# A small language-model tower on one core: token lists made on chip, half-tiles of experts, scan-based slabs and a new order

## The chip, the cores and the metric

The kernel runs on one core of a Trainium2 chip. Its engines are TensorE (PE in the profile; the loading of weights into it is PEld), VectorE (DVE), ScalarE (ACT), GpSimd (POOL) and SyncE (SP), each with its own in-order queue of instructions; data moves by DMA queues that SP and POOL start. The metric is device time in microseconds (us) of one execution.

## The reference

Token embeddings (rows of 256 values out of a table of 50257) plus a bias give h, 4 sequences of 512 tokens. Then an attention block in the manner of RWKV-7 and a mixture of experts with one expert per token:

```python
h = tok_ref(x, table, bias)                       # gather + bias
h = h + attn(layernorm(h), ...)
h = h + ffn(layernorm(h), ...)

# attn: six mixes of x and the token before; r, k, v by 256x256 weights
w = -softplus(-(w0 + tanh(xw @ w1) @ w2)) - 0.5   # decay
v = v + (v_first - v) * sigmoid(v0 + xv @ v1 @ v2)
a = sigmoid(a0 + xa @ a1 @ a2);  g = sigmoid(xg @ g1) @ g2
kk = normalised(k * k_k);  k = k * (1 + (a - 1) * k_a)
# per token and head (4 heads of 64), S is 64x64:
S = S * exp(-exp(w)) + (S @ -kk) (kk*a)^T + v k^T;  y = S @ r
y = groupnorm(y) * ln_w + ln_b + (sum(r*k*r_k)) * v
return (y * g) @ Wo

# ffn: 8 experts, top 1
gates = softmax(x @ w_red @ normalised(wg).T); idx = argmax; score = max
o = gelu(x @ W1[idx] + b1[idx]) @ W2[idx] + b2[idx]     # 256 -> 512 -> 256
return o * score
```

All of it is computed in float32.

## The kernel before, in words

The 2048 tokens are cut into 8 *slabs* of 256 (two chunks of 32 steps, for 4 sequences each). A slab goes through named steps: F (fetch from the table, layernorm, transposes, difference to the token before), P (preparation: mixes, k, r, v, the small two-layer products wup/vga/lg, decay, keys, the 32x32 matrices of a chunk in P.M), Q (the recurrence in chunk form: X0 to X3 and T0 to T3 invert a triangular matrix by doubling, W, A and S carry the state for chunk 0 and chunk 1), O (group norm, gate, `Wo`, the residual add), and R (router: second layernorm, logits, top 1, place of each token in its expert).

What sets the order is one table, `ORDER`. `turns()` walks it once per *turn*; an entry such as `P.M:1` means that in turn t the step P.M of slab t+1 is emitted. Each engine's block calls `emit(step, i)` in this one order and puts down only its own part, so every queue is in-order with the same interleaving: Q of one slab stands beside P of the next, O of the one before and so on. Waits are on semaphores named after what is ready (`yn_ok`, `kP_ok`, ...).

In the slab loop the lines that matter are these. On TensorE: P.cum (L895, L896) forms the cumulative decay in a chunk by products with the triangular constant `tri`; `by_token` L817 and L810 are the big projections; L822 decay's second layer; L860 lv; L868/L869 two first layers beside each other (64 columns each); L874/L875 the second layers of v and a; P.M is L926. On VectorE: L542 mixes, L585 to L601 the products for keys that end in `kP_ok`. On ScalarE: L418 to L422 the normalisation of keys through Ln and Exp, L386/L391/L395/L400 the activations, L446 the square, L449/L451 the group norm's Ln and Exp. On POOL: products of 128x512 (L270 to L303), the table gathers L265 and `R.put` (L309): each 4-byte token number is scattered to its place in a DRAM array `sorted_ids`, with a fill of it beforehand. On SP: normalised rows, residual and score of a slab are stored to DRAM `rows_of` (`store`, L240); after five stores the weights `W2` (4 MB) and two biases broadcast to all partitions (3 MB) are loaded.

After the last slab comes the tail. VectorE turns the counts per expert into a list of tiles (L729 to L754), POOL reads the token list back (L317), TensorE transposes it (L1160), VectorE patches it (`mine`). Then 23 tiles of 128 rows, each of one expert: gather of rows (L324), transposes (L1172), up product (L1180) with W1 at a run-time offset, +b1 (L769), gelu (L484), transposes (L1189), down (L1197), +b2 (L774), score and residual (L779), scatter to `out` (L331):

```python
for q in range(SORTED):
    turn_h(q)
    if q + 1 < SORTED:
        up_h(q + 1, e_next)
    if q + 2 < SORTED:
        up_x(q + 2)
    down_h(q, e)
```

## Time and profile before

| what | us |
|---|---|
| median of 3 runs (lowest, highest) | 582.91 (582.78, 587.66) |
| the profiled execution: time, span | 582.78, 581.0 |
| busy: TensorE, VectorE, ScalarE, POOL | 473.3, 311.7, 294.8, 206.5 |
| mean granted clock of TensorE | 0.873 |
| P.M of slabs 0 to 7 starts at | 51.6, 84.6, 126.7, 169.5, 215.3, 267.1, 310.7, 353.3 |
| last part of the recurrence ends | 421.6 |
| first tile's transposes start | 467.9 |
| 23 tiles, start to start | 4.12 each |

How to read it: every engine is busy for part of the time only, so the share tells which engine could be the bound, not that it is. The timeline of TensorE gives, for each group of matmuls, start, duration and, in brackets, the idle time ahead of it and what ended it. "issue" there means that no wait on another engine explains the gap. Matmul durations overlap a little, so distances between starts are what is to be added.

### The profile page before, as it was taken

The numbers are of one execution on the slowest core, as the hardware profiler recorded it, in microseconds if no ns is written. First come the engines' busy times: TensorE is split into PE (matmuls) and PEld (weight loads), VectorE is DVE, ScalarE is ACT, GpSimd is POOL, SyncE is SP. The second block draws the span as 40 slices with busy tenths as digits, with TensorE's granted clock in tenths as the row PEclk, the third lists the DMA queues.
The fourth block names the chain that finished last, engine by engine and source line by source line (L and its number), as shares of the span: only waits on it lengthen the run. The fifth ranks groups of instructions, "written<-read, shape, count | busy, mean of one in ns | idle before, by whom it ended". The sixth has DMA issues, their size and how long they took to land. (4 is left out here: it accounts for less than half of the span.)

```text
span 581.0 us, 19330 instructions
## 1 busy us (share of the span) xinstructions
PE 473.3 (81%) x8501; PEld 367.9 (63%) x8501; DVE 311.7 (54%) x722; ACT 294.8 (51%) x516; POOL 206.5 (36%) x180
## 2 busy tenths in 40 slices
PE   0568999989989989598998997999543069999991
PEld 0436687777778778377777776878442026767670
DVE  4439585696695686479679566441224203333331
ACT  2586755757847857385783771241242023333330
POOL 2306445245244246035235244211031224545421
PEclk9967998999988999799999996655755569999997
DMA  6260000000000003100100000101970132332310
GB/s 214 83 242 3 19 3 20 3 4 21 3 3 20 3 4 49 9 3 7 36 3 30 12 3 2 39 4 43 213 326 36 41 92 82 92 101 91 101 55 19
DMA packets 11221, 31.05 MB, mean 53 GB/s; under 512 B 2361, under 2 KB 3387, under 8 KB 10882
## 3 DMA queue, kind: packets, MB, share of 16 engines
q1 hardware_dynamic: 6850, 18.57, 9.5%
q0 software_dynamic: 4288, 11.24, 7.3%
q8 instruction: 68, 1.11, 0.9%
q14 instruction: 15, 0.12, 0.1%
HBM read 22.47 MB, written 7.34 MB: 51 GB/s over the span
## 5 line engine op out<-in xcount | busy, mean ns | idle before, releaser
L542 DVE SCALAR_TENSOR_TENSOR arena<-arena 128x256 f32<-128x256 f32 x96 | 51.5, 584 | 10.7 <-PE ps L860 10.3
L1180 PE MATMUL ps<-arena 128*128 x92 | 45.3, 615 | 0.3 <-issue 0.3
L1197 PE MATMUL ps<-arena 128*128 x184 | 43.8, 380 | 0.8 <-ACT arena L490 0.8
L331 POOL DMA_INDIRECT out<-arena x23 | 22.8, 993 | 55.9 <-DVE arena L779 55.9
L817 PE MATMUL ps<-arena 128*128 128x256 f32 x128 | 36.6, 434 | 5.5 <-issue 5.5
L810 PE MATMUL ps<-arena 128*128 128x256 f32 x128 | 37.3, 443 | 3.0 <-DVE arena L542 2.5
L769 DVE TENSOR_TENSOR arena<-ps,arena 128x512 f32<-128x512 f32 x23 | 15.9, 692 | 39.5 <-PE ps L1180 39.5
L1197 PEld LDWEIGHTS ps<-arena 128*128 128x128 f32 x184 | 33.2, 190 | 5.3 <-issue 1.5
L478 ACT COPY arena<-ps 128x256 f32<-128x256 f32 x23 | 8.6, 372 | 50.5 <-PE ps L1172 50.5
L817 PEld LDWEIGHTS ps<-arena 128*128 128x128 f32 x128 | 26.7, 218 | 11.3 <-issue 7.1
L810 PEld LDWEIGHTS ps<-arena 128*128 128x128 f32 x128 | 27.1, 221 | 8.3 <-issue 3.4
L278 POOL TENSOR_TENSOR arena<-arena 128x512 f32<-128x512 f32 x8 | 10.7, 1343 | 56.6 <-ACT arena L397 56.6
L301 POOL TENSOR_TENSOR arena<-arena 128x512 f32<-128x512 f32 x8 | 10.2, 1272 | 57.8 <-DVE arena L671 57.8
L274 POOL TENSOR_TENSOR arena<-arena 128x512 f32<-128x512 f32 x8 | 8.6, 1075 | 60.0 <-ACT arena L380 60.0
L926 PE MATMUL ps<-arena 64*32 64x64 f32 x1024 | 16.8, 230 | 12.3 <-DVE arena L601 12.3
L309 POOL DMA_INDIRECT sorted_ids<-arena x16 | 15.8, 989 | 30.3 <-DVE arena L718 27.4
L324 POOL DMA_INDIRECT arena<-rows_of,arena x23 | 22.1, 959 | 11.2 <-issue 6.7
L774 DVE TENSOR_TENSOR arena<-ps,arena 128x256 f32<-128x256 f32 x23 | 9.8, 425 | 29.9 <-PE ps L1197 29.9
L926 PEld LDWEIGHTS ps<-arena 64*32 64x32 f32 x1024 | 15.3, 113 | 15.2 <-DVE arena L601 14.9
L490 ACT COPY arena<-ps 128x512 f32<-128x512 f32 x23 | 13.5, 587 | 20.7 <-PE ps L1189 20.7
L1180 PEld LDWEIGHTS ps<-arena 128*128 128x128 f32 x92 | 16.2, 197 | 12.3 <-issue 12.3
L270 POOL TENSOR_TENSOR arena<-arena 128x512 f32<-128x512 f32 x8 | 10.2, 1277 | 28.8 <-DVE arena L553 28.8
(273 smaller groups left out, 1276.0 us busy)
## 6 DMA issues: line engine op xcount, KB each, us to landing
arena<-W SPq DMA_DIRECT2D x16, 512.0 KB, 11.2
rows_of<-arena SPq DMA_DIRECT2D x8, 513.0 KB, 6.5
arena<-b SPq DMA_DIRECT2D x1, 2048.0 KB, 21.2
arena<-W SPq DMA_DIRECT2D x4, 256.0 KB, 4.8
arena<-b SPq DMA_DIRECT2D x1, 1024.0 KB, 23.0
arena<-consts SPq DMA_DIRECT2D x1, 847.0 KB, 4.9
arena<-rows_of,arena POOLq DMA_INDIRECT x23, 3.5
out<-arena POOLq DMA_INDIRECT x23, 2.4
```

The lines of the kernel that those rows point to most:

```text
L278: P.tensor_tensor(v2nd, v2nd, vgate, ALU.mult).then_inc(s["vs_ok"], 1)
L309: pool.indirect_dma_start(out=id_at, out_offset=bass.IndirectOffsetOnAxis(ap=place[:, t:t + 1], axis=0), in_=cst["rows"][:, t:t + 1], in_o ...
L324: pool.indirect_dma_start(out=x_s[q % XB], out_offset=None, in_=rows_of[:, :], in_offset=bass.IndirectOffsetOnAxis(ap=mine[:, q:q + 1], ax ...
L331: pool.indirect_dma_start(out=out[:, :], out_offset=bass.IndirectOffsetOnAxis(ap=mine[:, q:q + 1], axis=0), in_=o_s[q % OB], in_offset=Non ...
L490: A.copy(hT[q % 2], ps[:, 4 + q % 2, :].rearrange("p (a t) -> p a t", a=HC)).then_inc(s["hT_ok"], 1)
L542: last = V.scalar_tensor_tensor(out=mix[j % 3][:, p, :], in0=xx[:, p].rearrange("p b t -> p (b t)"), scalar=mixed_by[MIXES[j]][:, p:p + 1] ...
L769: V.tensor_tensor(h_pre[q % 2], ps[:, 2 + q % 2, :], b1_sb[:, bass.ds(e * HID, HID)], ALU.add).then_inc(s["pre_ok"], 1)
L810: last = mul(pair(ps[:, bank, :], h2), w[:, kt, h2 * 128:(h2 + 1) * 128], src[:, kt, :], start=kt == 0, stop=kt == 1)
L817: last = mul(ps[:, bank, c * C:(c + 1) * C], src[:, kt, c * 128:(c + 1) * 128], w[:, kt, :], start=kt == 0, stop=kt == 1)
L926: last = mul(ps[quarter(b), bank, u * 2 * L:(u + 1) * 2 * L], chunk(src, h // 2, c)[half(hp), quarter(b)], ar[par][half(hp), h // 2, c, b, ...
L1180: last = mul(ps[:, 2 + q % 2, :], x_sT[q % 2][:, p, :], W1_sb[:, bass.ds(e * (2 * HID) + p * HID, HID)], start=p == 0, stop=p == 1)
L1197: last = mul(ps[:, 6 + q % 2, 0:C], hT[q % 2][:, m, :], W2_sb[:, bass.ds(e * (HC * C) + m * C, C)], start=m == 0, stop=m == HC - 1)
```

## The change

1. **Slab part.** The cumulative decay is made by VectorE with `tensor_tensor_scan` and a 0/1 constant `keep`. The bias w0 is added by ScalarE; the second layers of decay and a stand beside each other (P.wa), so do the two chunks of v (P.vg). v − v_first is made by VectorE out of PSUM. The embedding bias is added by VectorE. Most `tensor_tensor` with both inputs in SBUF become `scalar_tensor_tensor` with scalar 1.0. Q.W0 now waits for `yn_ok`. SP loads W2 after six stores, not five, and b1, b2 as 8 rows at the start.
2. **Token lists.** A token's place is split in row and low 7 bits (R.row), made into one-hot rows (R.hot), and TensorE multiplies them (R.tab), VectorE adds them to the table `held`. `R.put`, the fill, the DRAM array and the read-back go. Two lists are made from the table by products: E.L1 before slab 7 is routed, for full 64-row halves of slabs 0 to 6, and E.L2 for the rest.
3. **Tiles.** 20 tiles, 10 of each list, of two 64-row halves that each have an expert of their own. Half 0 takes weights at a run-time offset, half 1 from copies (`W1_mate`, `W2_mate`) that VectorE makes for every tile. Biases are added by products with a one-hot of 8 rows (`of_half`), gelu reads PSUM, and one VectorE operation finishes a tile.
4. **Order.** The table is new and has E steps for the last slab only: E.L1 to E.G4 in turn 9, the rest in turn 10.

```diff
 def turns():
-            if 0 <= turn + ahead < SLABS:
+            if 0 <= turn + ahead < SLABS and (step[0] != "E" or turn + ahead == SLABS - 1):
                 yield step, turn + ahead
...
-ORDER = """Q.S1:-1 O.sq:-1 P.lg:1 O.red:-1 Q.T2:0 P.tokb:0 O.yn:-1 P.tokk:0 R.xn:-2 Q.X3:0 P.cum:1 P.key:1 P.decay:1 P.ar:1
...
+ORDER = """E.G5:-3 F.stats:3 P.wa:1 Q.T1:0 E.G6:-3 E.G7:-3 P.g:0 O.red:-1 P.decay:1 R.xn:-2 E.G8:-3 P.cum:1 Q.X2:0 R.tab:-3
...
             sp
-            for i in range(SLABS - 3):
+            for i in range(SLABS - 2):
                 store(i)
...
             pool
-                elif step == "R.put":
-                    for t in range(i * CH, (i + 1) * CH):
-                        pool.indirect_dma_start(out=id_at, out_offset=bass.IndirectOffsetOnAxis(ap=place[:, t:t + 1], axis=0),
-                                                in_=cst["rows"][:, t:t + 1], in_offset=None).then_inc(s["ids_put"], 16)
...
             act
-                    act.wait_ge(s["wup_ps"], n)
+                elif step == "P.wa":
+                    act.wait_ge(s["wa_ps"], n)
+                    for h2 in range(2):
+                        last = A.activation(by_batch(sig_w, h2), pair(ps[:, 3, :], h2).rearrange("p (c b t) -> p c b t", c=CH, b=B), ACT.Sigmoid,
+                                            bias=head_of["w0"][:, h2:h2 + 1])
...
             dve
+                elif step == "P.cum":
+                    V.tensor_tensor_scan(sig_w, cst["keep"], sig_w, 0.0, ALU.mult, ALU.add).then_inc(s["cum_ok"], 1)
...
-                    V.tensor_tensor(k, k, t1, ALU.mult).then_inc(s["key_ok"], 1)
+                    V.scalar_tensor_tensor(out=k, in0=k, scalar=1.0, in1=t1, op0=ALU.mult, op1=ALU.mult).then_inc(s["key_ok"], 1)
...
+                elif step == "R.hot":
+                    for c in range(CH):
+                        V.tensor_scalar(hot_row[:, c, :], cst["iota128"], lohi[:, 1, c:c + 1], cst["rows"][:, i * CH + c:i * CH + c + 1], ALU.is_equal, ALU.mult)
+                        last = V.tensor_scalar(hot_lo[:, c, :], cst["iota128"], lohi[:, 0, c:c + 1], None, ALU.is_equal)
+                elif step == "R.tab":
+                    V.tensor_tensor(held, ps[:, 1, 0:128], held, ALU.add).then_inc(s["table_ok"], 1)
...
+                elif step == "E.G1":
+                    V.tensor_copy(W2_mate, W2_sb[:, bass.ds(mates[1] * (HC * C), HC * C)]).then_inc(s["w2b_ok"], 1)
+                    mates[0] = dve.value_load(owner[0][0:1, TL + 3:TL + 4], min_val=0, max_val=E - 1)
+                    V.tensor_copy(W1_mate[1], W1_sb[:, bass.ds(mates[0] * (2 * HID), 2 * HID)]).then_inc(s["w1b_ok"], 1)
+                    dve.wait_ge(s["o2_ps"], 2)
+                    V.scalar_tensor_tensor(out=o_s[1], in0=ps[:, 1, 0:C], scalar=x_s[1][:, 2 * C:2 * C + 1], in1=x_s[1][:, C:2 * C],
+                                           op0=ALU.mult, op1=ALU.add).then_inc(s["final_ok"], 1)
...
             pe
-                    for h2 in range(2):
-                        mul(pair(ps[:, 2, :], h2), sig_w[:, 0, h2 * 128:(h2 + 1) * 128], cst["tri"], start=True, stop=False)
-                        last = mul(pair(ps[:, 2, :], h2)[:, 128:256], sig_w[:, 1, h2 * 128:(h2 + 1) * 128], cst["tri"][:, 0:128], start=False, stop=True)
-                    last.then_inc(s["cum_ps"], 1)
...
+                elif step == "E.G1":
+                    pe.wait_ge(s["act_ok"], 2)
+                    for m in range(HC):
+                        last = nc.tensor.transpose(ps[:, 3, m * 128:(m + 1) * 128], h_act[1][:, m * 128:(m + 1) * 128], ident)
+                    last.then_inc(s["hT_ps"], 1)
+                    pe.wait_ge(s["xsT_ok"], 3)
+                    pe.wait_ge(s["w1b_ok"], 3)
+                    e = pe.value_load(owner[0][0:1, 2:3], min_val=0, max_val=E - 1)
+                    own[0] = e
+                    for to in range(2):
+                        mul(ps[half(to), 2, :], of_half(0, to, 2), b1_sb[0:E, :], start=True, stop=False)
+                    for p in range(2):
+                        mul(ps[half(0), 2, :], x_sT[0][:, p, half(0)], W1_sb[:, bass.ds(e * (2 * HID) + p * HID, HID)], start=False, stop=p == 1)
+                        last = mul(ps[half(1), 2, :], x_sT[0][:, p, half(1)], W1_mate[0][:, p * HID:(p + 1) * HID], start=False, stop=p == 1)
+                    last.then_inc(s["h_ps"], 1)
...
+                    pe.wait_ge(s["hT_ok"], 2)
+                    pe.wait_ge(s["w2b_ok"], 2)
+                    for to in range(2):
+                        mul(ps[half(to), 1, 0:C], of_half(0, to, 1), b2_sb[0:E, :], start=True, stop=False)
+                    for m in range(HC):
+                        mul(ps[half(0), 1, 0:C], hT[1][:, m, half(0)], W2_sb[:, bass.ds(e * (HC * C) + m * C, C)], start=False, stop=m == HC - 1)
+                        last = mul(ps[half(1), 1, 0:C], hT[1][:, m, half(1)], W2_mate[:, m * C:(m + 1) * C], start=False, stop=m == HC - 1)
...
+                elif step == "R.tab":
+                    if i == SLABS - 1:
+                        pe.wait_ge(s["final_ok"], 9)
+                    pe.wait_ge(s["hot_ok"], n)
+                    for c in range(CH):
+                        last = mul(ps[:, 1, 0:128], hot_row[:, c, :], hot_lo[:, c, :], start=c == 0, stop=c == 1)
```

What the new order does is shown at three places. A line number is that of the program it stands for; the names in brackets are the semaphores that an instruction waits for.

On TensorE before, around P.M (L926) in a turn: L810 is P.k of a later slab, L1130 the transposes of z, L1015 and L1021 are Q.A0:

```order
L810 MATMUL ps<-arena 128x256 [waits mix_ok]
L810 MATMUL ps<-arena 128x256 x3
L926 MATMUL ps<-arena 32x64 [waits kP_ok]
L926 MATMUL ps<-arena 32x64 x31
L926 MATMUL ps<-arena 32x64 [waits m_half]
L926 MATMUL ps<-arena 32x64 x15
L926 MATMUL ps<-arena 32x64 [waits m_half]
L926 MATMUL ps<-arena 32x64 x15
L1130 MATMUL ps<-arena 128x128 [waits z_ok]
L1130 MATMUL ps<-arena 128x128 x3
L907 MATMUL ps<-arena 128x2 [waits kk_ok]
L907 MATMUL ps<-arena 128x2 x3
```

On TensorE of the change, from the last step ahead of Q.W0 (L1421) to the transposes of z (L1562); L1883 is R.tab, L1321 P.g, L1313 P.vg, L1253 a transposition to token order, L1400 one of the T steps:

```order
L1883 MATMUL ps<-arena 128x128 [waits hot_ok,a_ok]
L1883 MATMUL ps<-arena 128x128
L1321 MATMUL ps<-arena 128x256 [waits g_ok,xT_ok]
L1321 MATMUL ps<-arena 128x256
L1313 MATMUL ps<-arena 128x256 [waits sig_ok]
L1313 MATMUL ps<-arena 128x256
L1253 MATMUL ps<-arena 128x128 [waits table_ok]
L1253 MATMUL ps<-arena 128x128 x3
L1400 MATMUL ps<-arena 64x32 [waits x_ok]
L1400 MATMUL ps<-arena 64x32 x15
L1421 MATMUL ps<-arena 32x64 [waits yn_ok]
L1421 MATMUL ps<-arena 32x64 x31
```

Q.W0 waits for `yn_ok`, where it had no wait on the O steps of the slab before it; the cumulative products are not there any more.

On ScalarE of the change, from O.sq (L555) on: L499 decay's sigmoid, L503 that of a, L507 t1, L517 the gate's copy, L558 and L560 the group norm's Ln and Exp:

```order
L555 ACTIVATE arena<-ps 128x512 [waits y_ps]
L499 ACT_TABLE_LOAD
L499 ACTIVATE arena<-ps,arena 128x2x4x32 [waits wa_ps]
L499 ACTIVATE arena<-ps,arena 128x2x4x32
L503 ACTIVATE arena<-ps,arena 128x256 x2
L507 ACTIVATE arena<-arena 128x256 [waits a_ok]
L507 ACTIVATE arena<-arena 128x256
L517 COPY arena<-ps 128x512 [waits g_ps]
L558 ACT_TABLE_LOAD
L558 ACTIVATE arena<-arena 128x8 [waits yvar_ok]
L560 ACT_TABLE_LOAD
L560 ACTIVATE arena<-arena 128x8 [waits lny_ok]
```

In the order before, the activations of decay and a stood elsewhere, and O.sq had the group norm's two right behind it; now seven instructions and a table load stand between them. The corresponding stretch of before is:

```order
L446 ACTIVATE arena<-ps 128x512 [waits y_ps]
L403 ACTIVATE arena<-ps 128x256 [waits lg_ps]
L449 ACT_TABLE_LOAD
L449 ACTIVATE arena<-arena 128x8 [waits yvar_ok]
L451 ACT_TABLE_LOAD
L451 ACTIVATE arena<-arena 128x8 [waits lny_ok]
```

On TensorE of the change, from the end of the first ten tiles (L1840, the last piece of tile 8's down product) to tile 10: L1883 is R.tab of slab 7, L1889 list 2, L1894 and L1899 the transposes of tiles 10 and 11, L1905 the bias of tile 10's up product:

```order
L1840 MATMUL ps<-arena 64x256
L1883 MATMUL ps<-arena 128x128 [waits hot_ok,final_ok,a_ok]
L1883 MATMUL ps<-arena 128x128
L1889 MATMUL ps<-arena 64x10 [waits listed]
L1889 MATMUL ps<-arena 64x10 x3
L1894 MATMUL ps<-arena 128x128 [waits xs_in0]
L1894 MATMUL ps<-arena 128x128
L1899 MATMUL ps<-arena 128x128 [waits xs_in1,xsT_ok]
L1899 MATMUL ps<-arena 128x128
L1902 TENSOR_LOAD arena [waits w1b_ok]
L1902 ISA x2
L1905 MATMUL ps<-arena 64x512 x2
```

Nothing stands there between the table, the list, the gather and the next tile.

## Rows read from the trace of the kernel before

**Rows 1.** The page's first section: busy time of each engine.

```profile
PE 473.3 (81%) x8501; PEld 367.9 (63%) x8501; DVE 311.7 (54%) x722; ACT 294.8 (51%) x516; POOL 206.5 (36%) x180
```

**Rows 2.** Timeline of TensorE (start, us, group, [idle before, releaser]); last row: windows, busy.

```profile
215.28 1.89 PE L926 MATMUL ps<-arena 64*32 64x64 f32 x128 [1.48 <-DVE arena L601]
239.51 3.15 PE L817 MATMUL ps<-arena 128*128 128x256 f32 x7 [5.18 <-issue]
267.07 1.89 PE L926 MATMUL ps<-arena 64*32 64x64 f32 x128 [1.50 <-DVE arena L601]
310.65 1.89 PE L926 MATMUL ps<-arena 64*32 64x64 f32 x128 [1.49 <-DVE arena L601]
353.27 3.25 PE L926 MATMUL ps<-arena 64*32 64x64 f32 x128 [3.43 <-DVE arena L601]
267.07:310.65 43.58, 41.50 (x1011) 33.45 (x1011) 33.95 (x78) 31.23 (x55) 17.95 (x14) 1.00 0.05 15
```

**Rows 3.** Timeline of TensorE, packed products and the cumulative decay.

```profile
288.21 0.43 PE L868 MATMUL ps<-arena 128*64 128x256 f32 x1
288.48 0.38 PE L868 MATMUL ps<-arena 128*64 128x256 f32 x1
288.48 0.38 PE L869 MATMUL ps<-arena 128*64 128x256 f32 x1
288.69 0.38 PE L868 MATMUL ps<-arena 128*64 128x256 f32 x1
301.01 0.70 PE L895 MATMUL ps<-arena 128*128 128x256 f32 x2
```

**Rows 4.** Timeline of POOL at the gap.

```profile
229.35 0.96 POOL L265 DMA_INDIRECT arena<-table,arena  x1 [0.30 <-issue]
243.74 1.32 POOL L274 TENSOR_TENSOR arena<-arena 128x512 f32<-128x512 f32 x1 [13.43 <-ACT arena L380]
```

**Rows 5.** Lines L587 and L589 (ns min/median/max), then timelines of POOL and ScalarE.

```profile
L587 DVE TENSOR_TENSOR arena<-arena x8: 686/1754/1759, 43.6 to 346.6; 128x512 f32<-128x512 f32 x8
L589 DVE SCALAR_TENSOR_TENSOR arena<-arena x8: 679/680/686, 44.3 to 348.3; 128x512 f32<-128x512 f32 x8
262.20 1.72 POOL L283 TENSOR_TENSOR arena<-arena 128x512 f32<-128x512 f32 x1 [0.57 <-ACT arena L407]
279.70 0.67 ACT L418 ACTIVATE arena<-ps,arena 128x512 f32<-128x512 f32 x1
298.33 1.28 ACT L449 ACT_TABLE_LOAD   x1
```

**Rows 6.** Windows, timelines of TensorE, VectorE and POOL in the tail; a DMA row.

```profile
360.00:400.00 40.00, 37.77 (x816) 32.85 (x816) 15.02 (x42) 11.57 (x21) 8.56 (x8) 0.59 0.05 16
419.33 0.63 PE L1105 MATMUL ps<-arena 32*32 32x64 f32 x10 [2.27 <-issue]
428.88 1.12 PE L1130 MATMUL ps<-arena 128*128 128x128 f32 x4 [7.27 <-POOL arena L303]
450.08 0.15 DVE L729 TENSOR_TENSOR arena<-arena 128x8 f32<-128x8 f32 x1
458.80 0.97 POOL L317 DMA_INDIRECT arena<-sorted_ids,arena  x1 [6.38 <-DMA sorted_ids<-arena]
467.87 0.66 PE L1172 MATMUL ps<-arena 128*128 128x128 f32 x2 [5.05 <-DMA arena<-rows_of,arena]
arena<-rows_of,arena POOLq DMA_INDIRECT x23, 3.5
```

**Rows 7.** Timeline of TensorE and VectorE in the tiles.

```profile
470.29 3.78 PE L1180 MATMUL ps<-arena 128*128 x4 [0.28 <-issue]
476.12 1.89 PE L1180 MATMUL ps<-arena 128*128 x4
480.24 1.89 PE L1180 MATMUL ps<-arena 128*128 x4
569.56 0.42 DVE L774 TENSOR_TENSOR arena<-ps,arena 128x256 f32<-128x256 f32 x1 [2.31 <-PE ps L1197]
```

More of the change, by code:

```diff
@@ L25 @@
 HC = HID // 128
-SORTED = TILES + E - 1
-ROWS = E * TILES + 1
+HALVES = TILES * 128 // 64
+TL = 10
 ROW = 2 * C + 1
@@ L1001, in emit @@
                         for b in range(B):
[L1002 removed]
+                            last = mul(ps[quarter(b), 4, half(h)], ar[par][half(1), h // 2, 0, b, 0:L], state[half(1), h // 2, b, :], start=False, stop=True)
                     last.then_inc(s["w_ps"], 1)
```

1568 lines of the change are left out of this document (1248 added, 320 removed).

## The prediction

> **What bounds it now.** I read the page first: TensorE is busy 473.3 of 581.0 us [rows 1], the other engines at most half. So TensorE's timeline comes next, cut at the one step that comes once a slab, P.M (L926). Its starts stand 43.58 apart in an ordinary turn (310.65 − 267.07), with 1.49 to 1.50 of idle just ahead, ended by L601, the last product that VectorE makes [rows 2]. In that turn TensorE is busy 41.50 of 43.58, so idle 2.1, two thirds of it there. One gap is no pattern: 5.18 at 239.51, in the middle of one product's pieces, with "issue" as its releaser [rows 2]; just before it a store, id scatters and table gathers come together, and POOL, its last gather issued at 229.35, starts nothing until 243.74 [rows 4]. From P.M of slab 7 (353.27) to the end of slab 7's last Q step (428.88 less the 7.27 of idle = 421.6 [rows 6]) pass 68.3 us, at a granted clock of 0.59 between 360 and 400 [rows 6]: near the lower of the two levels (1.2 GHz), with three idles near its end, one of them 2.27 at 419.33, 6.4 together. Then the tail is a relay: LN, logits, list, and a read-back of the list that POOL starts at 458.80 after waiting 6.38 for the scatter; the first gathered tile reaches TensorE at 467.87, 46.2 after Q ended [rows 6]. From there 23 tiles at 4.12 each (480.24 − 476.12); the last one's second bias is added at 569.56 to 569.98 [rows 7], and the end comes 11.0 later, at 581.0 [rows 1].
>
> The sum is made against the profiled execution, 582.78 us for a span of 581.0, so 1.8 lie around the span; its time is 0.1 under the median of the runs.
>
> **The slab loop.** Work removed from TensorE per turn: the cumulative decay (L895 and L896 in turn, two of each; the first takes 0.70 [rows 3], the four 1.58), and by packing products of two kinds or two chunks beside each other half of the second-layer products for decay, a and v, −0.53, and half of lv, −0.49. Added: the one-hot table, two 128x128 products, 0.49. TensorE's own work falls from 41.5 to 39.4. The pairs that are now beside each other cost what L868 and L869 show: both start at 288.48, the next at 288.69, 0.21 for two [rows 3].
>
> Does the turn fall to 39.4? The wait ahead of P.M goes: VectorE's products L587, L591 took mostly 1.75 where POOL ran (0.69 where it did not), and as scalar_tensor_tensor should take the 0.68 of L589; L589 ran at 262.10, inside POOL's L283 (262.20 to 263.92), in 0.68 all the same [rows 5]. That is some 2 us or more less ahead of L601, more than the 1.5. What is late next is ScalarE. Read along the new order, from the end of P.norm to Q.W0 its queue holds: the key chain with two table loads (L418 0.67 [rows 5], two loads of 1.28, two functions of 0.72: 4.7), lv and sa copies 0.7, tanh and la 0.75, carry and xT 1.0 after a wait of 1.2 for TensorE's transposes, square 0.6, a sigmoid table 1.28, decay and iclr 1.7, t1 1.09, gate 0.57, then for the group norm two loads and two small functions, 3.07 (twice the 1.28 of L449 [rows 5], 0.3 and 0.2), and yn on VectorE 0.7: 17.5 with semaphores. TensorE has 14.9 of work there. Q.W0 now waits for yn (both use PSUM bank 5), where before yn only fed POOL. After W0 the transposes of z wait for two POOL products, 1.28 + 1.60 against W0's 2.15: 0.8; and P.rt waits 0.45. The rest of the turn's work is 24.5. So 17.5 + 0.8 + 0.45 + 24.5 = 43.2 for 43.6: −0.4 a turn. The scan (128x512, on VectorE) is in no row at this size; between 0.68 (a product of that size) and twice the 1.75 of L587 [rows 5], I take 1.1, nearer the first, since POOL is idle for much of that stretch; it stands beside the group norm's loads with some 2.5 us of room, so only the upper end costs anything, 1 a turn.
>
> Slab terms: to the first P.M, −2.0 (cum and the unpacked halves are on that path); the first turn, −2.0, as TensorE's work falls, since no wait stands before its end; six turns at −0.4, −2.4; the jam −7 (267.07 − 215.28 = 51.8 [rows 2] is 8.2 over the ordinary turn; the puts are gone from POOL, the table gathers stay: I take most of it, since gathers come in other turns without a gap; bounds 0 and −8.2). M(7) to the end of Q.S1(7): −4.3: the three idles, 6.4 together, stand beside the 4 MB of W2 loads and the store that an add waits for; the loads now start a turn later. I take two thirds; bounds 0 and −6.4. Sum −17.7.
>
> **From Q's end to the first gathered tile.** Before, 46.2. Now, in the new order: square, sums, table loads, z 7.3 (the 7.27 ahead of 428.88 [rows 6]), transposes, Wo and the add, 13.6 in all; logits and top 1 about 2.7, statistics beside them, counts 1.05, row numbers 0.8, four one-hot products about 1.0, the table 0.9 and its add 0.3; list 1, thirteen small dependent steps 3.8 (of the kind at 450.08, 0.15 and a semaphore each [rows 6], 0.2 to 0.35), a product 0.6, four more steps 0.8, and a gather 4.4 (3.5 from issue to landing [rows 6], the generation of it and semaphores). Sum 30.0, −16.2. Gone are the scatter's wait of 6.38, the list's read from 458.80 and its transpose [rows 6], and slab 7's own second round of logits, which is now beside the first tiles.
>
> **The tiles.** Twenty instead of 23, but each dearer. Before: transposes 0.44, up 1.73, x 0.21, down 1.74 = 4.12. Now each half has its own weights; the two halves run as pairs in the array's two column halves, which by L868/L869 costs nothing more [rows 3]. Biases enter as products with 8 rows: 512 and 256 columns are 0.86 and 0.44 (half of an up, a quarter of a down). 5.42. And each tile changes four times between full-width and half-width form; the first L868, just after such a change, starts 0.27 before its successor, the next ones 0.21 [rows 3]: 0.06 a change, 0.23 a tile, pitch 5.65. The Trainium skill, "TensorEngine Tiling (Array Packing)", Key Properties, says that changing the tiling mode drains TensorE. The rows agree as to sign; at 0.1 each the pitch would be 5.82, 3 us more over all. VectorE copies 2 x 1024 elements a tile for the second half's weights; by L589 (0.68 for 512) at most 1.4 each, and the copy of W2 must be done within the 3.2 us of transposes and up: 0.48 (result) + 1.4 fits. The cover is those 3.2 us; were it gone, up to 1.9 a tile.
>
> Then the schedule: first down done 14 after landing (11.5 before), eight pitches 45.2; tile 8 ends at 59.2. There TensorE runs dry: the order has the table of slab 7 behind tile 8's *result* (final_ok 9), then list 2 (about 5 us of small steps), then a gather, and tile 9's second part behind tile 10's first. 0.5 + 1.2 + 5 + 4.4 = 11 idle, then two transposes, an up at the lower clock (3.78 as the first up at 470.29 before [rows 7]; the biases with it about 4.5), transposes, copy and down: 20 to tile 9's end. Ten pitches less one up: 53.7. Together 132.9 against 102.1 from 467.87 to 569.98 (where a result can be finished, the bias then being in): **+30.8**. The 11.0 from there to the end stay. Note what it means: of the 20 tiles none lies beside TensorE's slab work, since the first list needs slab 7's O steps done on VectorE's queue; only slab 7's router steps are beside them.
>
> **Sum.** 581.0 − 17.7 − 16.2 + 30.8 = 577.9; with 1.8 around the span **580**.
>
> **Rivals.** A measurement here tells 1% from no change: 577.1 and 588.7.
>
> A, the sum above, no change: its unknowns (jam 0 to −8.2, the idles at W2 0 to −6.4, switches 3, chain ±3) give 570 to 591. Chance 0.33.
>
> B, TensorE's own pace: were ScalarE's queue not on the path (loads that lie under waits that I count twice), the turn would be 41.0, 2.2 less over seven turns: 564. For it: TensorE is the busiest engine and loses 2 us of work a turn. Against: ten table loads of 1.28 a turn are 12.8 of ScalarE's time, and five of them stand before W0 in that stretch [rows 5]. Chance 0.28, faster.
>
> C, VectorE is not relieved: scalar_tensor_tensor beside POOL as slow as the products it replaces, which would put about 2.3 ahead of P.M in each of seven turns: 596, slower. Against it stands L589's 0.68 in all eight slabs [rows 5]. The Trainium skill, "GPSIMD Engine Reference", Specifications, has the contention for instructions with two SBUF inputs, and L589 has two; by that rule the rewrite gains nothing. The rows say otherwise. Chance 0.09.
>
> D, the jam stays, since it belongs to the table gathers and the store rather than the puts (which other turns have without it): +7 to 587, the top of no change. Chance 0.13.
>
> E, tiles cost more: halves don't overlap with 512 columns, or weights for the second half come late, or TensorE's register loads, two or more a tile behind a wait, show. It decides from 0.5 a tile above 5.65; at 0.8 over 18 pitches +14: 594, slower. Before, the same loads of the owner cost nothing visible (23 tiles at 4.12). Chance 0.17.
>
> **Numbers.** Forecast 580. Leaving out 2 in 10: below, the better half of B; above, the worse parts of C and E: 562 to 596. Faster: B nearly whole and a third of A, 0.40. Slower: C, most of E, a third of D and the top of A, 0.28. Within 1%: 0.32.
>
> **What would show it.** P.M starts 43.2 apart with no wait for VectorE before them, and a wait of TensorE for yn of 1 to 3 ahead of Q.W0: A; 41 apart: B; a wait at P.M: C. A long TensorE "issue" gap some 190 us in: D. The distance of two ups in the tiles: 5.65, or over 6.2 for E. An idle of 10 to 12 after the ninth tile. I am wrong altogether if the tail's first tile lands much earlier than 30 after Q's end, or the lower clock sits on the tiles, at up to twice each tile's cost.

## The result, and the profile after it

The changed kernel takes 664.25 us, the median of twelve runs (659.35 to 673.01); the kernel before took 587.15 on the same chip (twelve runs, 580.82 to 591.64). The ratio is 1.134 [1.128, 1.139]: 13% slower. I had forecast 580, with 596 as the upper end, and "slower" at 0.28. None of my cases holds this number.

The profiled execution of the changed kernel took 673.01 us, the longest of the twelve, so it shows some 9 us more than the median; its span is 671.2 against 581.0 before. Page of the changed kernel: busy times, then the busy tenths of TensorE and its granted clock in 40 slices of 16.8 us.

```profile
PE 568.9 (85%) x8862; PEld 405.9 (60%) x8862; DVE 337.8 (50%) x823; ACT 304.9 (45%) x533; POOL 165.6 (25%) x141
PE   0668998798989899879899989999945999669994
PEclk9978569969869678787866865555565999969998
```

TensorE is 95.6 us busier than before [rows 1], with some 360 more matmul records than the 8501 before. The third row says most of why: the clock is below full in most slices from the third on, and at 0.5 or 0.6 in eight in a row, the 24th to the 31st, in the first five of which TensorE is busy nearly all the time. (Of a kernel's runs some took over 1.5% longer than its quickest; the ratios in this document leave those out, the medians keep them.)

The 90.2 us more of span, cut at the same five places as in the prediction: up to the first P.M (L1357 now) −3.3 (forecast −2.0); from there to P.M of slab 7 **+68.3** (370.0 against 301.7; forecast −11.4, the turns and the gap together); from there to the end of slab 7's last Q step +0.4 (−4.3); from there to the first gathered tile −18.1 (28.1 against 46.2; −16.2); from there to the end **+43.0** (156.1 against 113.1; +30.8). Two of my five terms hold, the first and the fourth. The one I sized most carefully, the slab turns, has the wrong sign.

One turn of the slab loop, timeline of TensorE in the changed kernel (start, us, group, [idle before, releaser]); only its larger waits; the last row is of the windows view of that turn (window, length, busy of TensorE, its weight loads, VectorE, ScalarE, POOL, then granted clock, DMA share, GB/s).

```profile
276.62 1.75 PE L1381 MATMUL ps<-arena 64*64 64x32 f32 x32 [2.83 <-ACT arena L552]
291.79 1.11 PE L1421 MATMUL ps<-arena 32*32 32x64 f32 x64 [0.39 <-DVE arena L905]
295.21 0.66 PE L1562 MATMUL ps<-arena 128*128 128x128 f32 x4 [1.22 <-POOL arena L311]
297.44 1.86 PE L1335 MATMUL ps<-arena 128*128 128x2 f32 x8 [1.13 <-DVE arena L825]
300.02 1.92 PE L1407 MATMUL ps<-arena 64*64 64x32 f32 x32 [0.72 <-DVE arena L883]
246.77:302.92 56.15, 49.52 (x1012) 40.34 (x1011) 36.61 (x89) 32.77 (x58) 13.45 (x10) 0.80 0.03 12
```

The turn takes 56.15; I had said 43.2. It holds 6.6 of idle (I had 3.8) and 49.5 of busy TensorE (I had 39.4). So 2.8 of the 13 missing are longer waits, and 10.1 are TensorE's work taking longer: its clock is 0.80 over the turn, 1.00 before [rows 2], and some 1 of the 10 is work that I had left out (e13 below has two turns at clock 1.00). Two-microsecond windows of the same turn show where the clock falls, same columns:

```profile
272.00:274.00 2.00, 1.79 (x52) 1.03 (x40) 0.95 (x3) 1.97 (x3) 0.00 (x0) 1.00 0.00 0
274.00:276.00 2.00, 0.00 (x0) 0.00 (x0) 0.00 (x0) 1.98 (x4) 0.00 (x0) 1.00 0.00 0
278.00:280.00 2.00, 2.00 (x56) 1.65 (x57) 0.69 (x1) 0.00 (x0) 0.00 (x0) 0.50 0.03 8
292.00:294.00 2.00, 1.99 (x128) 1.71 (x116) 2.00 (x3) 1.98 (x4) 1.92 (x2) 1.00 0.03 8
298.00:300.00 2.00, 1.30 (x7) 1.22 (x7) 1.97 (x4) 0.65 (x2) 0.51 (x1) 0.50 0.00 0
302.00:304.00 2.00, 2.00 (x46) 1.67 (x50) 1.96 (x6) 1.21 (x3) 0.00 (x0) 0.50 0.00 0
```

TensorE runs at 2.4 GHz, stands still for 2.83, and is then at 1.2 GHz though it is busy without a break; it is back at 2.4 later in the turn, loses it again in the cluster of four waits between 291 and 300, and carries the low clock into the next turn.

What it waits for at 276.62 is one small copy. Timeline of ScalarE in the changed kernel:

```profile
271.62 1.28 ACT L529 ACT_TABLE_LOAD   x1
273.65 1.28 ACT L531 ACT_TABLE_LOAD   x1
274.94 0.72 ACT L531 ACTIVATE arena<-arena 128x512 f32<-128x512 f32 x1
276.11 0.37 ACT L552 COPY arena<-ps 128x256 f32<-128x256 f32 x1
```

Q.X1 (L1381) writes where sa stands (PSUM bank 4), so it waits until ScalarE has copied sa away (L552), and that copy stands in ScalarE's queue behind P.norm's logarithm and exponential, each with its table load. In the waits view of the changed kernel between the second and the last P.M this is the largest wait (us in total, times, longest):

```profile
PE ps L1381 <- ACT arena L552: 15.6, 6, 2.8
```

The cluster further on has another cause. Timeline of VectorE and POOL in the changed kernel, in order of time:

```profile
291.65 0.68 DVE L819 SCALAR_TENSOR_TENSOR arena<-arena 128x512 f32<-128x512 f32 x1
291.81 1.67 POOL L309 TENSOR_TENSOR arena<-arena 128x512 f32<-128x512 f32 x1 [1.53 <-DVE arena L905]
292.25 1.78 DVE L821 SCALAR_TENSOR_TENSOR arena<-arena 128x512 f32<-128x512 f32 x1
293.56 1.60 POOL L311 TENSOR_TENSOR arena<-arena 128x512 f32<-128x512 f32 x1
293.95 1.75 DVE L823 SCALAR_TENSOR_TENSOR arena<-arena 128x512 f32<-128x512 f32 x1
```

scalar_tensor_tensor costs 1.75 when it starts while POOL computes, just as the products that it replaced [rows 5], and L825, on which P.rt waits, comes last of that chain. L819 takes 0.68 although POOL's L309 lies over most of it: it had started 0.16 earlier. That is the form of L589, which I had read as immunity: it started at 262.10, 0.10 ahead of POOL's L283 at 262.20 [rows 5].

### The profile page after: what moved, and what is told of

The parts are those of the page before. It is cut to its first block and busy times, and to the rows that moved or that the text cites. A ratio compares the mean times of both kernels' runs of the same rounds, so it can differ in the third digit from the quotient of the medians.

```text
span 671.2 us, 19799 instructions
## 1 busy us (share of the span) xinstructions
PE 568.9 (85%) x8862; PEld 405.9 (60%) x8862; DVE 337.8 (50%) x823; ACT 304.9 (45%) x533; POOL 165.6 (25%) x141
## 5 line engine op out<-in xcount | busy, mean ns | idle before, releaser
L302 POOL TENSOR_TENSOR arena<-arena 128x512 f32<-128x512 f32 x8 | 10.3, 1283 | 217.6 <-ACT arena L517 217.6
L767 DVE SCALAR_TENSOR_TENSOR arena<-arena 128x256 f32<-128x256 f32 x96 | 48.2, 553 | 2.8 <-PE ps L1234 2.3
L1241 PE MATMUL ps<-arena 128*128 128x256 f32 x128 | 47.5, 536 | 0.0
L1234 PE MATMUL ps<-arena 128*128 128x256 f32 x128 | 37.8, 448 | 3.3 <-DVE arena L767 2.9
L1241 PEld LDWEIGHTS ps<-arena 128*128 128x128 f32 x128 | 33.7, 275 | 7.9 <-issue 1.0
L1234 PEld LDWEIGHTS ps<-arena 128*128 128x128 f32 x128 | 28.4, 229 | 9.7 <-issue 3.0
L1357 PE MATMUL ps<-arena 64*32 64x64 f32 x1024 | 26.0, 310 | 0.0
L1357 PEld LDWEIGHTS ps<-arena 64*32 64x32 f32 x1024 | 24.1, 163 | 2.6 <-issue 2.3
L1381 PE MATMUL ps<-arena 64*64 64x32 f32 x256 | 12.0, 253 | 15.6 <-ACT arena L552 15.6
L309 POOL TENSOR_TENSOR arena<-arena 128x512 f32<-128x512 f32 x8 | 12.5, 1562 | 42.7 <-DVE arena L905 42.7
L1381 PEld LDWEIGHTS ps<-arena 64*64 64x64 f32 x256 | 11.2, 173 | 18.7 <-issue 18.6
L868 DVE TENSOR_TENSOR arena<-ps,arena 128x512 f32<-128x512 f32 x8 | 5.5, 692 | 33.6 <-PE ps L1381 33.6
L1407 PE MATMUL ps<-arena 64*64 64x32 f32 x256 | 15.4, 292 | 6.1 <-DVE arena L883 6.1
L283 POOL DMA_INDIRECT arena<-table,arena x16 | 15.4, 961 | 13.8 <-DMA arena<-tokens 5.4
L1407 PEld LDWEIGHTS ps<-arena 64*64 64x64 f32 x256 | 14.4, 220 | 6.7 <-issue 6.7
L1270 PE MATMUL ps<-arena 128*128 128x128 f32 x32 | 7.9, 394 | 11.9 <-ACT arena L465 7.3
L1335 PE MATMUL ps<-arena 128*128 128x2 f32 x64 | 12.3, 314 | 6.4 <-DVE arena L825 6.4
L1335 PEld LDWEIGHTS ps<-arena 128*128 128x128 f32 x64 | 11.8, 276 | 8.1 <-DVE arena L825 7.9
```

Source lines behind the costliest of these rows:

```text
L283: pool.indirect_dma_start(out=res[:, t, :], out_offset=None, in_=table[:, :], in_offset=bass.IndirectOffsetOnAxis(ap=ids[:, t:t + 1], axis ...
L302: P.tensor_tensor(qg[par], rtv, gate, ALU.mult).then_inc(s["qg_ok"], 1)
L309: P.tensor_tensor(yn, yn, gw[par], ALU.mult).then_inc(s["yg_ok"], 1)
L767: last = V.scalar_tensor_tensor(out=mix[j % 3][:, p, :], in0=xx[:, p].rearrange("p b t -> p (b t)"), scalar=mixed_by[MIXES[j]][:, p:p + 1] ...
L1234: last = mul(pair(ps[:, bank, :], h2), w[:, kt, h2 * 128:(h2 + 1) * 128], src[:, kt, :], start=kt == 0, stop=kt == 1)
L1241: last = mul(ps[:, bank, c * C:(c + 1) * C], src[:, kt, c * 128:(c + 1) * 128], w[:, kt, :], start=kt == 0, stop=kt == 1)
```

## The experiments

Five places are compared throughout: the distance of P.M starts (the turn), the larger waits, the granted clock, the way from Q's end to the first tile, the distance of two ups (the pitch). Each ratio is against the kernel before on the same chip.

**Theory 1 (waits):** the turn is long because TensorE waits for ScalarE's copy of sa and for VectorE beside POOL, and each wait costs its own length and then a stretch at the lower clock. **Theory 2 (POOL):** contention of POOL and VectorE is the cause. **Theory 3 (work):** the packed and re-ordered slab work is itself dearer, or its mix of products holds the clock down, and the waits matter little.

### Moving the logarithm and the exponential (e1)

```diff
 P.norm (ScalarE)
     activation(inv, ps[:, 1, :], Relu, bias=less_least)   -> nmax_ok
-    activation(inv, inv, Ln, ...)                         -> lnk_ok
-    activation(inv, inv, Exp, scale=-0.5, bias=lift)
 ...
+P.ln:2, behind P.lwa:2 in ORDER: the two, each with its wait
```

> The changed kernel, with ScalarE's two table loads, Ln and Exp of P.norm emitted behind P.lwa's two copies instead of at P.norm (the Relu stays). ScalarE then copies sa for the recurrence's last step about 3 us sooner; it was idle 4.7 us later in the turn, where the Ln and Exp now fit. Theory 1 (the changed kernel's slab turn of 54 to 59 instead of 43 comes from TensorE's waits, the largest being 2.6 to 2.8 at L1381 for that copy, and TensorE's clock falls to half for some 6 us after each such wait): the wait falls under 0.3, the clock stays whole there, 5.5 a turn less over 7 turns, about 625. Theory 3 (the clock falls because of what TensorE runs, not because it waited): only the wait goes, 18 us, about 646. A third way: the wait moves to the P.key products, no gain.

Measured: 654.6 (before 598.8), ratio 1.108 [1.100, 1.116]. The 2.8 ahead of Q.X1 are gone, and new ones have come. Timeline of TensorE and a window of one turn:

```profile
281.69 0.71 PE L1884 MATMUL ps<-arena 128*128 128x128 f32 x4 [1.20 <-ACT arena L508]
283.38 1.11 PE L1322 MATMUL ps<-arena 128*128 128x256 f32 x4 [0.98 <-ACT arena L522]
245.26:298.28 53.02, 46.78 (x1011) 38.11 (x1010) 36.44 (x88) 33.26 (x60) 13.43 (x10) 0.85 0.04 12
```

The first is the product of the one-hot table behind ScalarE's sigmoid, the second P.lg behind its copy of the gate. The turn is 3 shorter, the kernel 2.6% or some 15 us (1.108 for 1.134), and the time is 30 over the 625 of theory 1. Moving the two functions moved the wait: I read this as ScalarE's queue being late as a whole, so that whatever stands at its end is waited for. e3 (the same new waits) and e8 (a shorter queue) agree.

### POOL's products on VectorE (e2), and both edits (e3)

```diff
-O.yn (POOL): yn * gw, then + qg
+O.yn (VectorE, behind yn): the same two as scalar_tensor_tensor
-P.vg (POOL): v2nd * vgate, then + v
+P.vc (VectorE, ahead of its sums): the same two as scalar_tensor_tensor
```

> The changed kernel, with four products of 128x512 taken from GpSimd and given to VectorE: the two of O.yn right behind yn, and the two of P.vg ahead of the sums in P.vc. Theory 2 (scalar_tensor_tensor of two SBUF inputs runs at 1.75 instead of 0.68 beside GpSimd, which delays rk, the transposes of T and the products for P.M, and with the waits at L1562, L1335, L1407 of 3.1 a turn the clock falls for some 10 us around P.M): L821 to L835 back to 0.68, the three waits nearly gone, P.M at 1.9 instead of 3.25, some 8 a turn less, about 608. If the four stay at 1.75 without GpSimd beside them, theory 2 is wrong. If only the waits go and the clock stays low (theory 3): about 642.

Measured: 649.5 (four runs, 624.1 to 653.5), no ratio; the median is 1.085 times that of the kernel before (598.8), the changed kernel's 1.131 times, so the edit gains some 27 us. The line that took 679/1770/1783 in the changed kernel (smallest, median, largest ns) is here

```profile
L812 DVE SCALAR_TENSOR_TENSOR arena<-arena x8: 685/686/693, 43.2 to 383.7; 128x512 f32<-128x512 f32 x8
212.46 1.77 PE L1382 MATMUL ps<-arena 64*64 64x32 f32 x32 [2.76 <-ACT arena L543]
182.64:235.94 53.30, 48.84 (x1012) 39.57 (x1011) 38.13 (x94) 33.61 (x59) 9.02 (x8) 0.82 0.05 17
```

so the contention is POOL's doing and goes with it. The wait for sa stays at 2.76 and the turn at 53.3. Theory 2 explains most of the cluster of short waits, not the turn. The trace is of a run of 646.1; the quickest of the four, 624.1, has none, and it matters below: it is 25 less than the median with no change in the kernel.

> The changed kernel with both edits, the late Ln and Exp on ScalarE and the four products on VectorE. Theories 1 and 2 together: TensorE's waits under 1.5 a turn, its clock whole from P.M of slab 1 on, turns of 40.5 to 43, the slab loop 75 to 85 us shorter: 583 to 592. Theory 3: about 625. If it is far above 592 with the waits gone, something else holds the clock down.

Measured: 645.2, ratio 1.092 [1.081, 1.103]; turns of 48 to 52.6 behind the first. Both edits together leave a turn far over the 43 of before, with TensorE waiting 9.5 in six turns ahead of P.lg for ScalarE's copy of the gate, and 5.0 ahead of the table's products. My expectation, which again priced the waits by their length alone, missed by more than 50 us. That is what sent me to the next one.

### One wait put into the kernel before (e5)

```diff
 Q.A1 (ScalarE), kernel before
+    for _ in range(10): copy(idle_out, idle_in)    # 128 columns, one after the other
     copy(sa, ps[:, 4, C:2 * C])
```

> The kernel before, with ten dependent copies of 128 columns on ScalarE ahead of its copy of sa in Q.A1 (about 2.5 to 3 us), so that TensorE waits that long once in a turn, at the place where it waits in the changed kernel. Nothing else differs. Theory 1: each wait is followed by some 6 us at half clock, so a turn grows by 2.8 + 3 and the whole by 40 or more: 625 to 640. Theory 3: only the waits, 8 x 2.8 less what slack takes: 600 to 605.

Measured: 641.7, ratio 1.079 [1.063, 1.094]. TensorE has the kernel before's own work, and one wait more a turn. Timeline and windows:

```profile
219.14 1.92 PE L967 MATMUL ps<-arena 64*64 64x32 f32 x32 [2.65 <-ACT arena L448]
219.00:221.00 2.00, 1.86 (x34) 1.83 (x34) 0.00 (x0) 1.97 (x5) 0.00 (x0) 0.50 0.00 0
229.00:231.00 2.00, 2.00 (x30) 1.67 (x30) 0.76 (x2) 1.99 (x6) 0.73 (x1) 0.50 0.00 0
236.00:238.00 2.00, 2.00 (x86) 1.55 (x87) 2.00 (x5) 0.59 (x1) 0.53 (x1) 1.00 0.05 12
```

The clock falls within the wait of 2.65 and stays at 1.2 GHz for 16 us of busy work behind it. The turns behind the first go to 50 to 55, and to 65 the one that holds the gap of the kernel before: 43 us more over the kernel for about 20 us of waiting (15.2 in six of the eight waits). This is theory 1 alone, without any of the change's work, and it gives over half of the change's loss (7.9% of 13.4%). Only the length of the low stretch was wrong in the expectation, 6 us for 16.

### Shortening ScalarE's queue (e8)

On top of e2, the logarithm and the exponential of P.norm and their two table loads are left out, so the keys' norm isn't computed.

```diff
-    activation(inv, inv, Ln, ...)
-    activation(inv, inv, Exp, ...)
```

> The changed kernel with the four products given to VectorE (as in the run with that edit alone), and the Ln and Exp of P.norm with their two table loads left out, so that the keys are scaled by another factor and ScalarE has 4.0 us less to do in each turn. Theory 1 (ScalarE's serial queue makes TensorE wait, and the waits bring the half clock): the wait of 2.7 goes and does not come back elsewhere, turns of 40 to 43, about 580. Theory 3 (the new order's own mix of products holds the clock down): turns of 47 or more with no waits to speak of, 625 or more.

Measured: 606.3 (before 591.5), ratio 1.027 [1.018, 1.035]. 4.0 less on ScalarE's queue in each slab (two loads of 1.28, two functions of 0.72) takes the ratio of the medians from e2's 1.085 to 1.025, some 35 us; against e2's quickest run (624.1, 1.058) it is 1.027, some 18. It lies between the 580 of theory 1 and the 625 of theory 3: the turns behind the first are 45 to 49, the wait for sa is gone, and 6.0 in six turns are left ahead of P.lg. A turn of it:

```profile
267.24:314.79 47.55, 44.93 (x1011) 36.36 (x1011) 33.47 (x87) 25.99 (x52) 7.15 (x6) 0.89 0.04 14
```

### Work added instead of waits removed (e9, e13)

If the clock is the cost, giving TensorE more to do in place of its waits should make the kernel faster; by theory 3 nothing is gained.

```diff
 Q.X1 (TensorE), on top of e2
+    if 1 <= i: for _ in range(6): mul(ps[:, 2, 0:256], ident, w_o[:, 0, :])    # never read
     pe.wait_ge(u_ok, ...)
```

> The changed kernel with the four products given to VectorE and, ahead of Q.X1's wait for the copy of sa, six products of 128x256 on TensorE whose result nobody reads: about 2.6 us of work in the place of the 2.7 us wait. ScalarE's queue and all else stay. Theory 1: TensorE is busy through the stretch, its clock stays whole, turns 43 to 45 instead of 50 to 53, 595 to 605, though work was only added. Theory 3: nothing gained, 645 or more.

Measured: 623.9, ratio 1.061 [1.054, 1.069]; 25.6 less than e2's median (another chip, whose kernel before was 7 faster, so about 18 by the ratios of the medians, 1.055 against 1.085). Against e2's quickest run, 1.058, it gains nothing, so this run alone shows that six products for the wait cost nothing, not that they gain. In the trace they take 2.9 in place of the wait, and the clock stays at 1.00 there; it falls behind the cluster around Q.W0. e13 adds one or two such products at each of Q.X2, P.lg, Q.W0 and Q.X3 as well.

> The changed kernel with the four products on VectorE and the six unread products ahead of Q.X1, and five more unread products (Q.X2, twice P.lg, Q.W0, Q.X3) into the stretch around Q.W0, where five waits of 0.26 to 0.85 stand within 10 us and the clock fell behind them in the run with only the six. Theory 1 as refined (short waits close together act like one long wait): clock 1.0 through nearly all turns, 45 to 46 instead of 49 to 50, about 605, again with work only added. If the clock falls there all the same, the thin products of that stretch are the cause: 624 or more.

Measured: 609.9 (before 590.5; four runs, 606.5 to 613.0), ratio 1.034 [1.026, 1.043]. By the ratios that is 14 us under e2's quickest run (1.058), and some 30 under its median (1.085). Windows: two turns of e13; then the stretch from P.M of slab 7 to the end of Q, of the changed kernel and of e13.

```profile
225.68:273.32 47.64, 45.48 (x1034) 36.58 (x1033) 35.38 (x92) 32.70 (x59) 7.15 (x6) 1.00 0.04 14
273.32:319.97 46.65, 45.14 (x1034) 36.37 (x1033) 33.92 (x87) 30.84 (x56) 7.15 (x6) 1.00 0.04 14
418.27:486.96 68.69, 67.91 (x1374) 58.38 (x1373) 24.45 (x88) 17.84 (x30) 9.51 (x8) 0.50 0.12 38
369.16:422.16 53.00, 50.13 (x1395) 42.49 (x1394) 28.22 (x94) 18.27 (x31) 6.87 (x6) 0.87 0.12 34
```

The two turns have 22 matmul records more (eleven products), and take 47.6 and 46.7, at clock 1.00, where the same two of e2 take 53.0 and 48.2, at 0.77 and 0.91, and the changed kernel's 56.2 and 56.4. (The other full turns of e13 take 45.0 to 50.0, at 0.90 to 0.97.) The last two rows are the clearest of the study: the changed kernel is busy 67.9 of 68.7 at 0.50, and e13, with the same work but for e2's edit, some twenty records more and 0.6 us of the next step in its window, 50.1 of 53.0 at 0.87. Theory 3 is refuted for the most part: eleven unread products, some 5 us by the rate of e9's six, lie within the 45.5, which leaves some 40 of the change's own work where I had said 39.4.

### The tiles: biases (e6) and halves (e7)

e6 leaves the biases of the experts out. e7 lets each pair of half-width products be one of 128 columns, with the first half's weights for both, so the second half's tokens get the wrong expert.

```diff
-    for h in (0, 1): mul(half(h), bias one-hot, b1/b2, start=True)          # e6: gone
-    for h in (0, 1): mul(half(h), h's rows, weights of h's expert)
+    mul(all 128 columns, rows, weights of the first half's expert)          # e7
```

> The changed kernel with the bias products of the 20 tiles left out (b1 and b2 are not added). The pitch of the tiles, 6.28 in the changed kernel: if the bias products cost what stands between their starts (1.01 and 0.59), 4.7; by the prediction's 0.86 and 0.44, 4.98. If VectorE's copies or the register loads behind them hold the pitch, it stays over 5.5.

> The changed kernel with each product of a tile at full width, 128 columns with the first half's expert for both halves (rows of the second half get the wrong expert); biases likewise, VectorE's copies stay. If the pairs of half width cost by the changes of form and by running less than fully beside each other: pitch 6.28 falls to 4.12 + 1.30 = 5.4. If not, it stays at 6.2, and the biases are the whole of it.

Measured: 617.7 and 666.6, one run each; the slab loop is the changed kernel's in both. Timelines of TensorE: two ups of the changed kernel and the second bias between them; two of e6; two and the second bias of e7.

```profile
543.22 1.07 PE L1688 MATMUL ps<-arena 8*64 8x512 f32 x4
546.46 0.65 PE L1701 MATMUL ps<-arena 8*64 8x256 f32 x4
549.50 1.07 PE L1716 MATMUL ps<-arena 8*64 8x512 f32 x4
```

```profile
528.78 0.64 PE L1747 MATMUL ps<-arena 128*64 128x512 f32 x1
533.49 0.64 PE L1771 MATMUL ps<-arena 128*64 128x512 f32 x1
```

```profile
615.26 1.12 PE L1946 MATMUL ps<-arena 8*128 8x512 f32 x2
618.44 0.69 PE L1957 MATMUL ps<-arena 8*128 8x256 f32 x2
621.43 1.12 PE L1970 MATMUL ps<-arena 8*128 8x512 f32 x2
```

The pitch is 6.28, without biases 4.71, with full-width products 6.17 (I had expected 5.4). So the halves cost 0.1 a tile and the biases 1.57, a quarter of the tile, for 8 rows of weights: here a product of 8 rows takes about what its columns would take with 128 rows. That leaves 0.5 over the 4.12 of before. In e6 each of a tile's four groups takes 0.14 to 0.16 longer than before (4.71 against 4.12), and in e7 some 0.1. Both still change form four times a tile, e6 between 128 and 64 columns, e7 between 128 and 8 rows; a tile without any such change was not built, so that the change of form costs this is likely, not shown.

### Parts of the change in the kernel before (e10, e11, e12)

e10 puts three unread products ahead of P.M's wait (seven for slab 7). e11 takes the on-chip lists alone: id scatters, id buffer and read-back out; the one-hot table (R.row, R.tab) and the list product in; the 23 tiles of 128 rows, the order and the slab work stay. e12 is both.

```diff
 P.M (TensorE)                                              # e10, e12
+    for _ in range(7 if i == SLABS - 1 else 3): mul(ps[:, 3, 0:256], ident, w_o[:, 0, :])
     pe.wait_ge(kP_ok, n)
-R.put: indirect DMA of token ids to sorted_ids             # e11, e12
+R.tab: table += hot_row^T x hot_lo                         # two 128x128 products
...
-    indirect_dma_start(out=list_f, in_=sorted_ids, ...); transpose
+    mul(ps[:, 0, 0:SORTED], held, sel)
```

> The kernel before with products that nobody reads (128x256) ahead of TensorE's wait for the keys at P.M: three in each turn, where it waits 1.5, and seven for slab 7, where it waits 3.4. If any idle brings the clock down, P.M of slab 7 and the 68 us behind it (clock 0.5 to 0.8) run at the whole clock, 15 to 25 less, about 560 to 568 where the kernel before takes 583. If the low clock after 353 comes from the thin mix of products there (no projections any more), nothing changes but for 0 to 3 added.

> The kernel before with one part of the change alone, the token lists made on the chip: place split in row and low bits, four one-hot products on VectorE, a table product on TensorE and its add, in each turn behind Q.T0 and O.out; the list of the 23 tiles by one product at the end. No scatter to DRAM, no fill, no read-back. Tiles, biases and the order stay. Expected: 46.2 from the end of Q to the first tile falls by the scatter's wait of 6.4, the read and transpose of about 4.5, less 2 for one-hots, table and product: 8 to 11 shorter; the jam of 8 near 230 may go as well. TensorE +0.49 a turn. About 570 to 576. If VectorE's added 1.7 a turn come on the path at P.M: 583 to 590.

> The kernel before with both the lists made on the chip and the unread products ahead of P.M. If each helps by itself they add up: 550 to 560. If the unread products do nothing: as the lists alone.

Measured on one chip beside the kernel before (590.5): e10 594.1, ratio 1.004 [1.000, 1.009]; e11 576.0 (564.4 to 589.6, six runs, no ratio); **e12 571.0 (555.8 to 572.4), ratio 0.946 [0.937, 0.956]**. e12 beats both kernels. Windows: the fifth turn of e10 and of e11; timeline of e11's list product and first tile.

```profile
213.48:270.26 56.78, 46.65 (x1016) 36.96 (x1017) 33.95 (x78) 31.57 (x55) 19.88 (x16) 0.88 0.12 16
216.18:260.52 44.34, 42.17 (x1014) 34.12 (x1014) 36.11 (x86) 31.26 (x55) 18.15 (x14) 1.00 0.07 21
448.26 0.62 PE L1175 MATMUL ps<-arena 128*128 128x23 f32 x2 [1.93 <-DVE arena L760]
454.10 0.66 PE L1187 MATMUL ps<-arena 128*128 128x128 f32 x2 [5.22 <-DMA arena<-rows_of,arena]
```

In e11 the fifth turn is 44.3 where it was 51.8 [rows 2], and the first tile comes 39.1 after Q's end instead of 46.2. In e10, which keeps the scatters, the gap is there. It is in every kernel of this study that has the scatters (the one before, e5, e10) and in none of the eleven without: rival D is refuted, and the −7 for it was right. e10 alone gains nothing: the three turns ahead of the gap (40.6, 42.8 and 43.6, at clock 1.00) take 4 less together than before, the two behind it (47.7 and 48.2, at 0.96 and 0.93) some 10 more, and why was not taken apart. What the filler adds to e11 isn't settled: the ranges of e11 and e12 overlap.

## Why the prediction was wrong

- **To the first P.M (−2.0), Q's end to the first tile (−16.2), the gap (−7):** right. −3.3 and −18.1 were measured; the gap is gone.
- **The turn (−0.4, "17.5 + 0.8 + 0.45 + 24.5"):** this step failed, and with it the forecast. It came out at +12.6 for the turn shown. Three things are wrong in it. The chain of ScalarE was counted from P.norm to Q.W0 and set against the sum of TensorE's work there; Q.X1, in the middle of it, waits for the copy of sa, and 2.6 to 2.8 of idle stand there whatever is late at the end. The VectorE chain was priced at 0.68 an instruction and costs 1.75. And the 24.5 and 14.9 of TensorE work were taken at full clock, a term for its loss behind waits being left at nothing. The last is some 9 of the 13 (10.1 less the 1 of work left out); e5 shows it by adding nothing but waiting, e13 by adding nothing but work to e2.
- **Why I didn't see the clock:** [rows 2] show a turn with one wait of 1.50 at clock 1.00, so I priced a wait by its length. The same rows hold the warning: 3.43 of idle ahead of the last P.M, with 3.25 for a group that takes 1.89 elsewhere, and I used 0.59 [rows 6] only as a fact about the tail. My last sentence named a low clock as what would make me wrong altogether, but on the tiles. The Trainium skill, "TensorE: Matmul & The Clock Gate", section "A second HAM failure mode: psum-queue depth-cycling", tells of a kernel in which short idles between groups of matmuls make the clock go to and fro, and of the throughput lost by that. The cluster at 291 to 300 (0.39, 1.22, 1.13, 0.72, clock 1.00 and then 0.50) agrees, and so does e13, where the cluster is filled and the clock stays at 1.00 in the two turns shown.
- **Rival C (0.09):** its mechanism is true, its price was not: I had 16 us, and e2, which takes part of the contention away, is some 27 us quicker. I dismissed it on one row. The Trainium skill, "GPSIMD Engine Reference", Specifications, says that POOL contends with VectorE's instructions that have two SBUF inputs. It was right, and my reading of L589 wrong: in the changed kernel all 25 scalar_tensor_tensor of this size with both inputs in SBUF between 40 and 441 us that start while POOL computes are slowed (24 take 1.75 to 1.78, one 1.06), and all 34 others take 0.67 to 0.69. The two start times in my own sentence held the answer.
- **P.M(7) to Q's end (−4.3):** nothing came (+0.4). The idles did go (TensorE is busy 67.9 of 68.7), but the clock is 0.50, below the 0.59 of [rows 6], and gave it all back.
- **The tiles (+30.8):** mechanism right, size short by 12.2: fill +1.0, eight pitches +5.1, the dry stretch after the ninth tile +1.6 (4.12 of idle for the list and 4.62 for the gather, where I had 11), the last eleven tiles +6.9, the end −2.4. The failed term is the pitch, 5.65 for 6.28. Of the 0.63, 0.27 are biases (1.57 for 1.30) and 0.36 the rest (4.71 against 4.35), where I had 0.06 for each of four changes of form and e6 shows about 0.15 a group. By its sign, a distance over 6.2, this is rival E, but none of E's causes: the halves cost 0.1 (e7), and without the biases the pitch is 4.71 with VectorE's copies and the register loads still there (e6).

Put together: without the clock the change would probably have been slower too. e13, which buys most of the clock back, is 3.4% over the kernel before, but part of that is the added products. Its span is 23.7 over the one of before: −2 to the first P.M, +18 to P.M of slab 7 (the added products, some 5 a turn, are in it and lie in part in waits), −16 from there to Q's end, −19 to the first tile, +43 in the tiles. An estimate for the turn of the changed kernel at full clock: its 6.6 of idle and some 40 of work make 47, against 43.6 before. The lists are a gain, the half tiles a loss, and the slab part with its new order a loss that hides most of its size in the clock.

**What stays open.** Not every fall of the clock has a long wait ahead of it. Timeline of TensorE in the changed kernel and in e12, then the windows of one turn of e10 and of e12:

```profile
263.47 3.53 PE L1241 MATMUL ps<-arena 128*128 128x256 f32 x8
90.74 0.58 PE L1025 MATMUL ps<-arena 32*32 32x64 f32 x10 [0.56 <-issue]
86.47:127.11 40.64, 39.17 (x990) 31.24 (x989) 27.19 (x48) 24.85 (x44) 16.76 (x13) 1.00 0.04 10
86.84:135.71 48.87, 47.79 (x989) 37.48 (x989) 27.64 (x47) 25.17 (x44) 16.93 (x13) 0.79 0.03 8
```

The eight records of L1241 take 3.53, at 0.50 for most of it, with no idle over 0.19 in the ten microseconds before; in e13, behind the same products, they take 1.98. In the e12 run that was traced the clock falls at an idle of 0.56 and stays at 0.50 for 20 us, in a turn that e10 runs at 1.00 with more idle in all. So what decides whether a wait costs the clock isn't known from these runs, and it need not be the same in two runs of one kernel, whose times differ by up to 30 us (e2). Why e1's and e3's turns hardly fall below 50 with waits of up to 1.4 and 2.9 wasn't taken apart wait by wait. The stretch after P.M of slab 7 is slow in the kernel before too; e10's seven products ahead of it didn't cure it there (P.M itself takes 1.90 and not 3.25, but the clock is 0.79 over 360 to 400 and the time no less), e13's six ahead of Q.X1 and the others did for the most part in the changed order. A version of the changed order with a shorter ScalarE queue and the 23 full tiles wasn't built.

## What to carry to other kernels

Price a wait of a nearly full TensorE by what follows it, not by its length: look at the granted clock in windows of a few microseconds behind each wait of the trace, and where a re-ordering moves a wait from 1.5 to 2.7, or makes one into four, take the work behind it at half the clock as a case of its own, and time several runs, since the clock of one kernel differs from run to run (0.78 to 0.84 over e2's four). Before you call an instruction free of contention on one row, compare its start with the start of the other engine's. And split a change that has a gain and two costs: the lists alone, with three products that nobody reads, make 3 to 5% where the whole lost 13%.
